# Group norm statistics by two products with ones, and a new order of layer norm, group norm and splits

## What was changed

It does the following.

- The statistics of a batch no longer go to DRAM and back to every partition. TensorE multiplies a 128x128 matrix of ones by the column of means, VectorE forms the spread of each partition, and a second product sums that. The two columns lie in bank 3 (bank 4 in the last batch).
- The layer norm statistics and the normalised rows of tile n + 2 are made at the end of tile n; before, those of tile n + 1 were made at the start of tile n.
- `h_tmp` has four chunks for two. `n_tmp` is gone: ScalarE writes the fp16 half first and then the fp32 value over `slots` in place.
- At the first tile of a batch the group norm's application and split stand behind the third chunk; before, behind the second.
- ScalarE's last copy of the w13 preparation stands behind the next tile's normalisation, and in the FFN its second copy of block sums stands behind the copies of the sixth products.

```diff
-        h_tmp = place(80, [P, 2, T])
+        h_tmp = place(76, [P, KC, T])
-        n_tmp = place(174, [P, 2, T])
-        gn_rows = place(84, [P, P, 2])
-        gn_dev = place(85, [P, P])
+        ones = place(207, [P, P])
...
-            def gather_statistics(b):
-                pool.wait_ge(gn_mv_done, b + 1)
-                pool.sem_inc(passed, 1)
-                pool.dma_start(gn_dram, gn_mv).then_inc(gn_out, 16)
-                pool.wait_ge(gn_out, 16 * (b + 1))
-                pool.sem_inc(passed, 1)
-                pool.dma_start(gn_rows.rearrange("p q s -> p (q s)"),
-                               gn_dram.rearrange("(one q) s -> one (q s)", one=1).to_broadcast([P, 2 * P])
-                               ).then_inc(gn_in, 16)
+            def power1(n):
+                pool.wait_ge(ln_var, n + 1)
+                nc.gpsimd.tensor_tensor(rstd, var_eps, neg_half, ALU.pow).then_inc(ln_rstd, 1)
...
-                        if not (last and t == TPB - 1):
-                            pool.wait_ge(ln_var, n + 2)
-                            nc.gpsimd.tensor_tensor(rstd, var_eps, neg_half, ALU.pow).then_inc(ln_rstd, 1)
+                        if prep == "max" and t == 0:
+                            power1(1)
...
-                            pool.wait_ge(n_read, KC * n + c + 1)
+                            pool.wait_ge(n_done, KC * n + c + 1)
...
+                        if not (last and t >= TPB - 2):
+                            power1(n + 2)
                         if t == TPB - 1:
-                            gather_statistics(b)
                             if prep == "w2":
                                 butterflies(t, 2)
...
                 for c in range(KC):
                     act.wait_ge(gn_done, b)
-                    act.wait_ge(n_done, KC * n + c - 1)
-                    nc.scalar.activation(n_tmp[:, c % 2, :], slots[:, KC * t + c, :], ACT.Identity,
-                                         scale=gn_a[:, c:c + 1], bias=gn_b[:, c:c + 1]).then_inc(n_hi, 1)
                     if c < KC - 1:
                         act.wait_ge(n_used, (KC - 1) * (n - 1) + c + 1)
                     else:
                         act.wait_ge(wo_ready, TC * n)
                     act.sem_inc(passed, 1)
                     nc.scalar.activation(n_t[:, c, 0:T], slots[:, KC * t + c, :], ACT.Identity,
+                                         scale=gn_a[:, c:c + 1], bias=gn_b[:, c:c + 1]).then_inc(n_hi, 1)
+                    nc.scalar.activation(slots[:, KC * t + c, :], slots[:, KC * t + c, :], ACT.Identity,
                                          scale=gn_a[:, c:c + 1], bias=gn_b[:, c:c + 1]).then_inc(n_read, 1)
+            def high_w13_sums(n):
+                act.wait_ge(comb, 4 * (n - TPB + 1))
+                halves = stage_h.rearrange("p (m i l w) -> p l i m w", m=4, i=7, l=2)
+                copy(halves[:, 0, 3:7], column_blocks(stage_b, slice(0, 4))).then_inc(prep_hi, 1)
...
                     if wo and t > 0:
                         normalise_batch(b, t, n)
+                        if prep == "w13":
+                            high_w13_sums(n - 1)
...
-                        if c == 1 and wo and t == 0:
+                        if c == 2 and wo and t == 0:
                             normalise_batch(b, t, n)
...
                     if half == 1 and more:
-                        high_h(st + 1, 1)
+                        high_h_blocks(st + 1, 1)
                     for tp in range(2):
                         act.wait_ge(q6_ready, 2 * hb + tp + 1)
                         copy(up1[tp], chain_b[tp][:, :]).then_inc(v2_copied, 1)
+                    if half == 1 and more:
+                        high_h_sums(st + 1, 1)
...
-            def batch_variance(b):
+            def batch_spread(b, bank):
...
+                dve.wait_ge(gn_sum, 2 * b + 1)
+                dve.sem_inc(passed, 1)
+                nc.vector.tensor_scalar(gn_mean, ps[bank][:, 0:1], 1.0 / P, None, ALU.mult).then_inc(gn_stat, 1)
                 after(1)
+                nc.vector.tensor_scalar(gn_dev, gn_mv[:, 0:1], gn_mean, None, ALU.subtract).then_inc(gn_stat, 1)
                 after(2)
+                nc.vector.scalar_tensor_tensor(out=gn_spread, in0=gn_dev, scalar=gn_dev, in1=gn_mv[:, 1:2],
+                                               op0=ALU.mult, op1=ALU.add).then_inc(gn_stat, 1)
+            def batch_variance(b, bank):
+                dve.wait_ge(gn_sum, 2 * b + 2)
+                dve.sem_inc(passed, 1)
+                nc.vector.tensor_scalar(gn_var, ps[bank][:, 1:2], 1.0 / P, EPS, ALU.mult, ALU.add).then_inc(gn_stat, 1)
...
-                    if qkv and not (last and t == TPB - 1):
-                        dve.wait_ge(xa_in, 16 * (n + 2))
-                        ln_statistics(xa, ln_stat, ln_var, n + 1)
...
                             if wo and t == 0 and c == 0:
-                                batch_variance(b - 1)
+                                batch_spread(b - 1, 3)
+                            if wo and t == 0 and c == 1:
+                                batch_variance(b - 1, 3)
...
-                                if wo and t == 0:
-                                    split_n(n)
+                            if wo and t == 0 and c == 2:
+                                split_n(n, t)
...
+                        if not (last and t >= TPB - 2):
+                            dve.wait_ge(xa_in, 16 * (n + 3))
+                            ln_statistics(xa, ln_stat, ln_var, n + 2)
                         chunk_statistics(n, t, KC - 1)
                         if t == TPB - 1:
                             dve.wait_ge(out_stat, KC * (n + 1))
                             dve.sem_inc(passed, 1)
                             nc.vector.bn_aggr(gn_mv, gn_stats).then_inc(gn_mv_done, 1)
+                        if not (last and t >= TPB - 2):
+                            dve.wait_ge(ln_rstd, n + 3)
+                            normalise(xa, xa, ln_done)
...
+            def sum_means(b, bank):
+                pe.wait_ge(gn_mv_done, b + 1)
+                nc.tensor.matmul(ps[bank][:, 0:1], ones, gn_mv[:, 0:1], start=True, stop=True).then_inc(gn_sum, 1)
+            def sum_spreads(b, bank):
+                pe.wait_ge(gn_stat, 4 * b + 3)
+                nc.tensor.matmul(ps[bank][:, 1:2], ones, gn_spread, start=True, stop=True).then_inc(gn_sum, 1)
...
+                            if c == 0 and wo and t == 0:
+                                pe.wait_ge(wo_read, TC * n)
+                                sum_means(b - 1, 3)
+                            if c == 1 and wo and t == 0:
+                                sum_spreads(b - 1, 3)
...
+                    if final and t == TPB - 1:
+                        pe.wait_ge(r_read, KC * NT)
+                        pe.wait_ge(kv_done, KC * NT)
+                        sum_means(b, 4)
+                        sum_spreads(b, 4)
```

More of the change, by code:

```diff
@@ L155, in adaln_block_kernel @@
         gn_stats, gn_mv = few(TPB * KC * 6), few(2)
-        gn_total, gn_mean, gn_spread = few(1), few(1), few(1)
+        gn_mean, gn_dev, gn_spread = few(1), few(1), few(1)
         gn_var, gn_rstd = few(1), few(1)
@@ L216, in row_blocks @@
             return tile.rearrange("p (q two d) -> p two q d", two=2, d=P)[:, h]
-        gn_dram = nc.dram_tensor("gn_scratch", [P, 2], F32).ap()
         gates_dram = nc.dram_tensor("gates_scratch", [1, NB * D], F32).ap()
@@ L276, in adaln_block_kernel @@
         gn_mv_done = sem("gn_mv_done")
-        gn_out = sem("gn_out")
-        gn_in = sem("gn_in")
+        gn_sum = sem("gn_sum")
         gn_stat = sem("gn_stat")
@@ L544, in after @@
                     pool.sem_inc(passed, 1)
-                pool.wait_ge(gn_stat, 7 * (b + 1))
+                pool.wait_ge(gn_stat, 4 * (b + 1))
                 nc.gpsimd.tensor_tensor(gn_rstd, gn_var, neg_half[:, 0:1], ALU.pow).then_inc(gn_step, 1)
@@ L757, in modulate1 @@
                     act.wait_ge(t1_ready, KC * n + c + 1)
-                    if not (isinstance(n, int) and KC * n + c < 2):
-                        act.wait_ge(h1_done, KC * n + c - 1)
+                    if not (isinstance(n, int) and n == 0):
+                        act.wait_ge(h1_done, KC * (n - 1) + c + 1)
                     act.sem_inc(passed, 1)
-                    nc.scalar.activation(h_tmp[:, c % 2, :], ps[c][:, :], ACT.Identity, scale=coef(ln_a, norm, b, c),
+                    nc.scalar.activation(h_tmp[:, c, :], ps[c][:, :], ACT.Identity, scale=coef(ln_a, norm, b, c),
                                          bias=coef(ln_b, norm, b, c)).then_inc(h1_hi, 1)
@@ L777, in high_h, with high_h_blocks @@
             def high_h(st, kk):
+                high_h_blocks(st, kk)
+                high_h_sums(st, kk)
+            def high_h_blocks(st, kk):
                 done = 2 * st + kk
@@ L783, in high_h, with high_h_sums @@
                 copy(hop[:, 0:3, 2 * kk, :], h_sum[:, 0:3]).then_inc(h2_hi, 1)
```

(54 more changed lines are left out.)

## What the kernel has to compute

```python
h = _layernorm(x, axis=-1) * (1 + ca) + sa
# attention on h
r = sigmoid(einsum('btd,ed->bte', h, Wr))
k = einsum('btd,ed->bte', h, Wk)
v = einsum('btd,ed->bte', h, Wv)
scaled = k * v / clip(scale, 1e-10, None)[None]
state = cumsum(scaled, axis=1) * scale[None]
out = r * state
mean = mean(out, axis=(1, 2), keepdims=True)
var = mean(square(out - mean), axis=(1, 2), keepdims=True)
normed = (out - mean) * rsqrt(var + GN_EPS) * gn_weight + gn_bias
x = x + ga * einsum('btd,ed->bte', normed, Wo)
# FFN on the layer norm of the new x
h = _layernorm(x, axis=-1) * (1 + cb) + sb
hidden = fwht(silu(h @ W1.T) * (h @ W3.T))
x = x + gb * (hidden @ W2.T)
```

## The kernel as it stood

| | |
|---|---|
| median of three runs | 2764.84 us |
| the profiled execution | 2768.68 us, span 2766.9 us |
| busy: TensorE (PE) | 2568.7 us, 93% |
| busy: VectorE (DVE) | 1759.5 us, 64% |
| busy: ScalarE (ACT) | 1106.9 us, 40% |
| busy: GpSimd (POOL) | 1096.8 us, 40% |
| attention, 0 to about 915 us: PE busy from 915 us on | 1792.65 of 1852 us |
| chain that ended last | PE 68%, POOL 8%, issue 6%, DVE 5%, DMA 3%, ACT 3% |

### One profiled run, no edit

How to read it: one execution, slowest core, us unless ns; L and a number is a source line. 1 busy time by engine, 2 the same in 40 slices (tenths; PEclk the granted TensorE clock), 3 DMA queues, 4 the chain that set the end, 5 groups by cost and what they waited for, 6 DMA issues and landing times.

```text
span 2766.9 us, 37373 instructions
## 1 busy us (share of the span) xinstructions
PE 2568.7 (93%) x14432; PEld 1435.4 (52%) x14432; DVE 1759.5 (64%) x2211; ACT 1106.9 (40%) x1602; POOL 1096.8 (40%) x748
## 2 busy tenths in 40 slices
PE   6998988988886899999999999999999999999998
PEld 2344434434433364665646556465564655646556
DVE  7776666557745576576656757657665674755645
ACT  3234434434324435344343533534344253343432
POOL 0114454456875533422523523342352243333323
PEclk9999999999998999999999999999999999999999
DMA  7232233233233432532342343253234334324321
GB/s 260 107 122 103 90 122 144 88 124 114 99 115 121 179 137 94 185 111 90 103 183 94 111 168 107 94 184 112 86 102 175 100 108 174 118 84 151 108 93 67
DMA packets 100042, 340.78 MB, mean 123 GB/s; under 512 B 7188, under 2 KB 22804, under 8 KB 92568
## 3 DMA queue, kind: packets, MB, share of 16 engines
q1 hardware_dynamic: 99544, 337.84, 34.6%
q0 software_dynamic: 320, 0.53, 0.1%
HBM read 282.74 MB, written 55.60 MB: 122 GB/s over the span
## 4 chain that ended last, share of the span: by engine, by line
PE 68%; POOL 8%; issue 6%; DVE 5%; DMA 3%; ACT 3%; DVEq 0%; POOLq 0%; ACTq 0%
PE bank L1612 12%; PE bank L1616 12%; PE bank L1614 12%; PE bank L1686 7%; PE bank L1688 7%; PE bank L1689 7%; DMA arena<-w_scratch 3%; PE bank L1456 2%; PE bank L1457 2%; PE bank L1458 2%; POOL arena L689 2%; DVE arena L1046 2%; PE bank L1464 1%; POOL arena L638 1%; ACT arena L752 1%
## 5 line engine op out<-in xcount | busy, mean ns | idle before, releaser
L1612 PE MATMUL bank<-arena 128*128 128x512 f16 x1792 | 680.9, 380 | 27.9 <-DVE arena L1241 10.2
L1614 PE MATMUL bank<-arena 128*128 128x512 f16 x1792 | 680.8, 380 | 0.0
L1616 PE MATMUL bank<-arena 128*128 128x512 f16 x1792 | 680.5, 380 | 0.0
L752 ACT ACTIVATE arena<-bank 128x512 f32<-128x512 f32 (+1 forms) x486 | 288.3, 596 | 900.4 <-PE bank L1616 714.4
L1686 PE MATMUL bank<-arena 128*128 128x256 f16 x1792 | 495.2, 276 | 29.7 <-issue 29.7
L1688 PE MATMUL bank<-arena 128*128 128x256 f16 x1792 | 495.1, 276 | 0.0
L1689 PE MATMUL bank<-arena 128*128 128x256 f16 x1792 | 494.9, 276 | 0.0
L752 ACT ACTIVATE arena<-arena 128x512 f16<-128x512 f32 (+4 forms) x392 | 356.4, 950 | 203.9 <-POOL arena L723 59.1
L1456 PE MATMUL bank<-arena 128*128 128x512 f16 x768 | 302.3, 394 | 68.1 <-ACT arena L752 41.7
L718 POOL TENSOR_TENSOR arena<-arena 128x512 f32<-128x512 f32 x64 | 95.1, 1487 | 650.4 <-DVE arena L1359 451.2
L1457 PE MATMUL bank<-arena 128*128 128x512 f16 x768 | 301.4, 392 | 0.0
(11 more groups left out here) (152 smaller groups left out, 3709.4 us busy)
## 6 DMA issues: line engine op xcount, KB each, us to landing
arena<-w_scratch SPq DMA_DIRECT2D x128, 896.0 KB, 4.6
arena<-w_scratch SPq DMA_DIRECT2D x112, 512.0 KB, 3.3
arena<-x SPq DMA_DIRECT2D x32, 1024.0 KB, 5.2
arena<-x_scratch SPq DMA_DIRECT2D x32, 1024.0 KB, 7.2
x_scratch<-arena SPq DMA_DIRECT2D x16, 1024.0 KB, 3.9
out<-arena SPq DMA_DIRECT2D x16, 1024.0 KB, 6.0
w_scratch<-arena SPq DMA_DIRECT2D x8, 1792.0 KB, 7.0
arena<-w SPq DMA_DIRECT2D x8, 1024.0 KB, 7.6
```

What stands on the lines that cost most here:

```text
L752: return nc.scalar.activation(dst, src, ACT.Copy, scale=scale)
L1612: nc.tensor.matmul(psum[:, :], buf[:, kk, 2 * w, :], hop[:, h, 2 * kk, :], start=(first and kk == 0), stop=False, skip_group_check=True)
L1614: nc.tensor.matmul(psum[:, :], buf[:, kk, 2 * w, :], hop[:, h, 2 * kk + 1, :], start=False, stop=False, skip_group_check=True)
L1616: end = nc.tensor.matmul(psum[:, :], buf[:, kk, 2 * w + 1, :], hop[:, h, 2 * kk, :], start=False, stop=(last and kk == 1), skip_group_chec ...
```

## Expected

The prediction took TensorE, busy 93% of the span, to bound the kernel. Its terms, 12 (last batch end) + 27 (FFN) + 30 (attention) = 69 us of 2764.84, gave 2695 us, range 2662 to 2730.

## Timing with the edit

The edit saved 2.7% of the run time.

After the change the kernel takes 2692.06 us (median of 4 runs, 2691.44 to 2692.61) against 2766.19 us before (2758.64 to 2774.13) in the same comparison: 74.1 us less, a ratio of 0.9732 with a 95% interval of 0.9704 to 0.9759.

What follows compares the result with a forecast made beforehand.

Steps and rivals of the forecast that it cites:

- the FFN's term: FFN: moving ScalarE's waiting copy behind the copies that release TensorE removes about 27 of 29.7 us of TensorE's waits.
- that of the last batch end: Last group norm: products with ones replace the DMA exchange, and about 12 of TensorE's 20.0 us of wait go.
- that of the attention's order: Attention: no two-buffer alternation and an earlier layer norm take away 30 of TensorE's 54 us of waits for ScalarE and VectorE.
- a step that failed: Attention: layer norm done a tile earlier, so its power no longer stands behind long GpSimd work; part of the 30 us.
- the strongest way to the other side: Eleven tiles: VectorE waits for GpSimd's power ahead of output rows, 9 us each, 99 against 69, about 2795 us; slower 0.03.

## Afterwards

### Why the prediction was right

The kernel took 2692.06 us and 2695 was forecast. The sum, 69 us, came near the 74.1 measured, partly by luck, since its errors offset each other. Read from the two profiles, which differ by 76.7 us, the FFN's term was 11.6 us too small (27 forecast, 38.6 found), that of the last batch end 2.3 too small (12 forecast, 14.3 found in the attention's last tile) and that of the attention's order about 6 too large (30 forecast, 23.8 found in the rest of the attention). Behind the last one stands a step that failed.

**The main cause is one ScalarE copy in the FFN.** Of the 74.1 us, moving that copy alone, in the kernel of before, gave 45.4 us (2720.73 us). Before, TensorE stood 4.25 us at the end of each of seven steps for copies queued behind one that waited for GpSimd. The forecast saw this, and took 27 of the 29.7 us of recorded waits. This is the term that was mis-sized: the waits also left the following products slow. Behind the first wait, 5.17 us of products ran at a granted clock of 0.52, near the lower of TensorE's two levels (1.2 and 2.4 GHz), which lost about 2.5 us; over all seven it was about 14.0. The FFN with the copy moved alone took 43.9 us less, 29.7 of waits and 13.7 of TensorE's busy time. In the whole change the FFN gained 38.6: there TensorE waited 13.4 us for weight loads, against 9.0 before and 8.6 with the copy moved alone. Why these waits grew isn't shown.

**The products with ones were sized well, and are a small part.** The forecast put 12 us on the last batch end and nothing on the other three. The coefficients came 4.1 us after the statistics, where 4 to 5 were estimated without a row behind it, and TensorE's wait there fell from 20.0 to 5.3 us. With the DMA exchange put back in the new order the kernel took 2701.01 us, 9.0 more; that wait was 20.4 us again, the last tile 13.4 us longer, and the stretch ahead of that tile, with the three other batch ends, differed by under 2 us.

**The attention's order: the total was near, but its two reasons don't add up.** The forecast took 30 of 54 us of waits for two reasons: ScalarE's group normalisation no longer alternates with VectorE's subtraction through two buffers, and the layer norm is made a tile earlier. The runs show that either suffices against ScalarE's delay. With both taken back the kernel took 2713.76 us, 21.7 more than after the change, and batches 1 and 2 their old 362 us; with the alternation back alone 2680.54, with the layer norm back alone 2678.23. So each step alone gains 33 to 36 us, and the second one then loses: 11.5 us for the buffers' removal, 13.8 for the earlier layer norm. The step that failed is that the earlier layer norm helps beside the removed buffers: there it costs 13.8 us. One place of this cost was named as the strongest way to the other side, the layer norm's power ahead of the output rows. In the batch that transforms w2 it puts GpSimd's butterflies later, TensorE's Hadamard products wait 33.3 us instead of 21.8, and the three tiles take 172.2 us instead of 164.6. It was priced at 9 us in eleven tiles and is felt in a few.

**What the forecast didn't see** is that VectorE's work in batches 1 and 2 now meets GpSimd's. In one tile of batch 1 the four subtractions take 10.66 us (6.45 with the layer norm back), and the layer norm's normalisation 5.72 (1.91 with it back). TensorE's waits for VectorE in these batches rose from 3.4 to 25.3 us. With the alternation back, the subtractions of that tile ended 3.7 us earlier and these waits were gone over both batches; that GpSimd is the cause is read from the timelines and was not tried by itself.

### What to carry to other kernels

A wait of TensorE is priced with the products behind it: the granted clock of the next microseconds says how much. A copy that waits for another engine belongs behind the copies that release TensorE, and such an order is worth looking for before an exchange is rebuilt: here it was worth five times the new products (45.4 us against 9.0). When a change cuts two links of one chain, undo each alone, since the second cut can cost more than it gives.

### What the runs showed of the hardware

VectorE's subtraction with two operands of 128x512 in SBUF took 0.69 us with GpSimd idle:

```profile
314.75 0.69 DVE L1053 TENSOR_TENSOR arena<-arena 128x512 f16<-128x512 f32 x1 [0.65 <-ACT arena L754]
```

It took 2.67 us on average (10.66 for four) while GpSimd ran without a break, at the end two subtractions of 3.55 and 4.50 us. In the kernel with the alternation back, a VectorE product with one operand in PSUM took 0.75 us during GpSimd's instruction (300.35 to 304.88), and the next one, with both in SBUF, took 3.58 and ended at 305.43, 0.55 us behind GpSimd's end; with GpSimd idle that product took 0.75 as well. So a product with both operands in SBUF was held until GpSimd's instruction was over, and one with an operand in PSUM was not. One tile in SBUF can be enough to be slowed: the layer norm's normalisation, with one tile and two columns as operands, took 5.72 us for four beside GpSimd's work and 1.91 with GpSimd idle.

The Trainium skill's page "SBUF — State Buffer", section "Who interferes with whom", states that a VectorE instruction with two SBUF inputs contends with a GpSimd instruction that reads SBUF, and that issue order decides who blocks. By that rule the product with both operands in SBUF, issued after GpSimd's instruction, is held, and the traces agree: 3.58 us against 0.75.
